# Attention of a two-layer block: keys turned once for three steps and placed by DMA, values of three steps gathered in one bank

## The chip, the cores and the metric

The kernel runs on one core of one Trainium2 chip. The metric is the device time of one execution in microseconds (us), the median of several runs.

## The reference

The whole reference is a stack of four parts over x of shape (4, 512, 256): a state-space scan, a mixture of experts with SiLU, an attention, and a mixture of experts with GELU. Each part is fed a layer norm, and its layer-normed result is added back. The change lies in the third part, the attention with 32 query heads, 8 key heads, head size 8, and rotary position:

```
q = einsum('bsd,ed->bse', x, Wq)   # 32 heads of 8
k = einsum('bsd,ed->bse', x, Wk)   #  8 heads of 8
v = einsum('bsd,ed->bse', x, Wv)   #  8 heads of 8
q, k = rope(q), rope(k)
qg = q.reshape(b, 8, 4, s, 8)
attn = softmax(einsum('bkgqd,bkld->bkgql', qg, k) / sqrt(8))
out = einsum('bkgql,bkld->bkgqd', attn, v)
return einsum('bsd,ed->bse', out, Wo)
```

Everything is float32, so the matrix products are made from parts: a number is split into a high part that TensorE's fast 32-bit format holds and the low rest.

## The kernel before

**Steps.** The attention runs over 32 steps (`NSTEPS`), one for each pair of a batch and a key head. A step has 4 query heads (`GQ`) that share its keys, 512 tokens, and so 4 blocks of 128 tokens (`TB`) by 4 heads: 16 score tiles of 128 x 512 (`NX`). Buffers of a step exist three times (`NU`), and p is the step's number modulo three. The first step and the last four are written out; 27 steps run in a hardware loop of nine rounds of three.

**Operand rows.** A query or key of 8 numbers takes a slot of 32 columns (`SLOT`): its high part, its low part and its high part again in the order that makes the products come out, and two columns for the row's maximum. `rows` builds these for one step on GpSimd: two casts and a subtraction for the keys and the same for the queries, the key row copied four times, once for each head (L1375 to L1386).

**Turning.** TensorE turns the rows (four transposes of 128 x 128 into bank 7, L1558). For the keys of a step (`keys`), ScalarE then copies each head's 32 rows to its own place in the tile KT, which is zero elsewhere, four activations of 32 x 512 (L1665). So head h's keys lie in rows 32h to 32h+31 of KT[:, p, h], and a product with all 128 query rows picks head h alone. For the queries, one copy of 128 x 512 (L1670). When the maxima of a step are known, the queries are turned a second time with the negated maximum in their two columns (`with_max`, L1675).

**Work of a step.** Scores (L1582): 16 matmuls of 512 columns into three banks, each reduced by VectorE to a row maximum (L1710). Then the same product the other way round, with the maximum already subtracted (`transposed`, L1591): 16 matmuls into three other banks, each turned to exponents by ScalarE (L1685). Then `values` (L1600), once for each block k of keys: four matmuls side by side on 32 columns each, each issued in two passes, that add up in bank 6 over the four blocks; a column of ones beside the values gives the sum of the exponents. When a step's last block is in, VectorE copies bank 6 out (`copy_out`, L1724), TensorE turns it back into bank 6 (`output`, L1607), and VectorE divides by the sums: one reciprocal and one multiplication (`normalise`, L1729 and L1732).

**Order.** The order on each engine is written out by hand. TensorE's `step` (L1610) goes over n = 0 to 15: the exponent-side matmul n of this step, a score matmul of the next step or (from n = 9) of the step after, and at fixed n the rest: the previous step's last value group at n = 3, the query turn at n = 5, the output turn at n = 7, value groups of this step at n = 10, 12 and 14, the turn with maxima at n = 11, the turn of the keys of three steps later at n = 15. ScalarE goes over the exponents and puts the four key copies behind exponents 0, 1 and 2 and the query copies behind 5 and 11. VectorE goes over the maxima of the next two steps, with `copy_out` behind the maximum of score 12 and `normalise` behind the maxima of a step. SyncE and its DMA queue have no work in the steps. Engines meet by semaphores that count up.

Of the kernel before, what the change touches and what calls it, by code (L numbers as in the profile page):

```python
# [22 lines left out]
P = 128  # L23
NB, L, D = 4, 512, 256
T = NB * L
NT, TB = T // P, L // P
# [43 lines left out]
def program(nc, a, out, ctx):  # L70
# [1258 lines left out]
    with ExitStack() as s:  # L1329
# [3 lines left out]
        Rk = sb(s, "rk", [P, NSTEPS, TB, HD])  # L1333
# [10 lines left out]
        Ks = sb(s, "k_rows", [P, NU, TB, GQ, SLOT])  # L1344
        Vs = sb(s, "v_rows", [P, NU, TB, SLOT])
        qm_ps, rows_hi_built, rows_built = sem("qm_ps"), sem("rows_hi_built"), sem("rows_built")
        C_qm_ps = NU
# [5 lines left out]
        def row_parts(it, p):  # L1353

            q = of_step(Rq, it).rearrange("p i (h d) -> p i h d", d=HD)
            k = of_step(Rk, it).unsqueeze(2).to_broadcast([P, TB, GQ, HD])
            return q, k, Qs[:, p, :, :, 0:HD], Ks[:, p, :, :, 0:HD]

        def first_rows_hi(it):

            q, k, qhi, khi = row_parts(it, it)
            act.activation(khi.bitcast(F32R), k, ACT.Copy)
            act.activation(Ks[:, it, :, :, 2 * HD:3 * HD].bitcast(F32R), k, ACT.Copy)
# [3 lines left out]
        def rows_lo(eng, it, p):  # L1367

            q, k, qhi, khi = row_parts(it, p)
            eng.wait_ge(rows_hi_built.handle, rows_hi_built.at(it + 1))  # L1370
            take_waits(eng)
            pool.tensor_tensor(Ks[:, p, :, :, HD:2 * HD], k, khi, ALU.subtract)
            pool.tensor_tensor(Qs[:, p, :, :, 2 * HD:3 * HD], q, qhi, ALU.subtract).then_inc(rows_built.handle, 1)

        def rows(eng, it, p):  # L1375
# [4 lines left out]
            q, k, qhi, khi = row_parts(it, p)  # L1380
            pool.memset(Qs[:, p, :, :, M_HI:M_LO + 1], 0.0)  # L1381
            pool.tensor_copy(khi.bitcast(F32R), k)
            pool.tensor_copy(Ks[:, p, :, :, 2 * HD:3 * HD].bitcast(F32R), k)
            pool.tensor_copy(qhi.bitcast(F32R), q)
            pool.tensor_copy(Qs[:, p, :, :, HD:2 * HD].bitcast(F32R), q).then_inc(rows_hi_built.handle, 1)
            rows_lo(eng, it, p)  # L1386


        with ExitStack() as s0:
# [24 lines left out]
            with nc.Block() as block:  # L1414
# [57 lines left out]
                def _(eng):  # L1472
# [3 lines left out]
                    pool.memset(Ks[:, :, :, :, :], 0.0).then_inc(pool_chain.handle, 1)  # L1476
                    eng.wait_ge(pool_chain.handle, pool_chain.next())
                    pool.memset(Vs[:, :, :, :], 0.0).then_inc(pool_chain.handle, 1)
                    eng.wait_ge(pool_chain.handle, pool_chain.next())
                    for p in range(NU):  # L1480
                        pool.memset(Ks[:, p, :, :, M_HI:M_LO + 1], 1.0).then_inc(pool_chain.handle, 1)
                        eng.wait_ge(pool_chain.handle, pool_chain.next())
                    pool.memset(Vs[:, :, :, HD:HD + 1], 1.0).then_inc(row_zeros.handle, 1)
                    for t in range(NT):
# [6 lines left out]
                        if t in BUILD_AFTER:  # L1491
                            rows_lo(eng, BUILD_AFTER.index(t), BUILD_AFTER.index(t))

# [3 lines left out]
        with ExitStack() as s0:  # L1497
# [5 lines left out]
            rec = sb(s0, "rec", [P, TB * GQ])  # L1503
            exp_table = sb(s0, "exp_table", [P, 1])
            names = ("k_ps", "k_ready", "q_ps", "q_ready", "score_ps2", "max_done", "m_hi_ready", "m_ready",
# [412 lines left out]
```

## Time and profile before

| | |
|---|---|
| median of 3 runs | 1483.58 us (1482.78 to 1484.62) |
| the profiled execution | 1482.08 us |
| its span, first to last instruction | 1480.1 us |
| mean granted TensorE clock over the span | 0.873 |
| attention steps, first exponent to last | 686.3 to 1171.7 us |

All rows below come from the one profiled execution. Its time is the span and some 2 us around it. Times in rows count from the start of the span. A timeline row merges neighbouring instructions of one line; its second number is then the length of all of them, and matmuls overlap in the pipeline, so the distance between starts, not the length, says what one costs. PEld is the load of weights into TensorE, which a value group begins with. The clock is 1.00 throughout the attention steps.

### The profile page before, as it was taken

How to read it: one execution, taken by the hardware profiler on the slowest of the kernel's cores; microseconds unless marked ns; L12 is line 12 of the kernel's file. 1: busy time of each engine (PE TensorE's matmuls, PEld its weight loads, DVE VectorE, ACT ScalarE, POOL GpSimd, SP SyncE). 2: the span in 40 equal slices, each digit the busy share in tenths (PEclk: the TensorE clock that was granted, in tenths of full speed). 3: DMA queues.
4: the chain of work that ended last, by engine and by line, in shares of the span. 5: the costliest groups of instructions: out<-in, count | busy, mean ns of one | idle time of the engine just before them, and what ended most of it. 6: DMA issues, size and time to landing. Idle time of an engine off the chain costs nothing. (4 is left out here: it accounts for less than half of the span.)

```text
span 1480.1 us, 20250 instructions
## 1 busy us (share of the span) xinstructions
PE 1069.9 (72%) x5462; PEld 632.6 (43%) x5462; DVE 1033.7 (70%) x1987; ACT 800.6 (54%) x1577; POOL 503.2 (34%) x573
## 2 busy tenths in 40 slices
PE   1738787763358991168999999999999838568830
PEld 0312222221247881064555545545544435467730
DVE  5589999987763554856777777777777375736646
ACT  2746464426514441425777878777787556334422
POOL 4056666653713435361111111111110031524444
PEclk9959999995758996577999999999999967789975
DMA  2000000019002335100000000000000062004334
GB/s 71 0 0 0 1 0 0 0 30 238 12 1 86 122 112 171 36 0 1 1 0 0 0 0 0 0 0 0 0 0 1 1 183 69 0 29 132 128 95 124
DMA packets 51265, 60.99 MB, mean 41 GB/s; under 512 B 7628, under 2 KB 44098, under 8 KB 51202
## 3 DMA queue, kind: packets, MB, share of 16 engines
q1 hardware_dynamic: 43618, 39.49, 8.8%
q0 software_dynamic: 7584, 20.72, 4.7%
q8 instruction: 32, 0.52, 0.1%
q14 instruction: 31, 0.25, 0.1%
HBM read 39.48 MB, written 20.71 MB: 41 GB/s over the span
## 5 line engine op out<-in xcount | busy, mean ns | idle before, releaser
L1710 DVE TENSOR_REDUCE mx<-PS 128x1 f32<-128x512 f32 x512 | 330.8, 684 | 118.6 <-PE PS L1582 118.6
L1685 ACT ACTIVATE probs<-PS 128x512 f32<-128x512 f32 x512 | 285.3, 615 | 103.8 <-PE PS L1591 98.4
L1591 PE MATMUL PS<-qT_max,kT 128*128 128x512 f32 x512 | 232.5, 458 | 14.4 <-ACT probs L1685 12.6
L1582 PE MATMUL PS<-kT,qT 128*128 128x512 f32 x512 | 196.7, 409 | 1.1 <-ACT qT L1670 0.7
L695 POOL TENSOR_TENSOR hC<-h,Cb 128x1024 f32<-128x1024 f32 x64 | 150.5, 2352 | 80.9 <-DVE h L675 79.6
L1591 PEld LDWEIGHTS PS<-qT_max,kT 128*128 128x128 f32 x512 | 96.1, 189 | 162.6 <-ACT probs L1685 153.9
L569 PE MATMUL PS<-hC,ident 128*128 128x512 f32 x256 | 129.5, 629 | 22.5 <-POOL hC L695 21.9
L675 DVE TENSOR_TENSOR_SCAN h<-dA,PS 128x1024 f32<-128x1024 f32 x64 | 145.5, 2275 | 0.0
L1600 PE MATMUL PS<-probs,v_rows 128*32 128x512 f32 x1024 | 136.4, 605 | 2.1 <-DVE o L1732 1.5
L1381 POOL MEMSET q_rows<- 128x32 f32 x30 | 3.9, 128 | 382.1 <-PE PS L1558 381.5
L185 PE MATMUL PS<-ident,YN 128*128 128x128 f32 x128 | 34.7, 448 | 131.8 <-ACT YN L251 131.8
L1582 PEld LDWEIGHTS PS<-kT,qT 128*128 128x128 f32 x512 | 98.9, 194 | 17.3 <-DVE mx L1710 6.7
L631 ACT ACTIVATE dA<-dtT,Aneg 128x511 f32<-128x511 f32 (+1 forms) x128 | 83.8, 711 | 32.9 <-DVE h L675 32.8
L664 DVE TENSOR_TENSOR PS<-PS,uT 128x1024 f32<-128x1024 f32 x64 | 78.9, 1232 | 9.7 <-PE PS L553 6.1
L185 PEld LDWEIGHTS PS<-ident,YN 128*128 128x128 f32 x128 | 18.5, 203 | 147.3 <-ACT YN L251 147.3
L1665 ACT ACTIVATE kT<-PS 32x512 fp32r<-32x512 f32 x128 | 74.9, 585 | 9.3 <-PE PS L1558 6.9
L569 PEld LDWEIGHTS PS<-hC,ident 128*128 128x128 f32 x256 | 45.9, 195 | 78.8 <-POOL hC L695 43.5
L1054 POOL DMA_INDIRECT xg_silu<-xs_silu,gidx_silu x47 | 44.6, 949 | 90.5 <-PE PS L871 58.7
L1054 POOL DMA_INDIRECT xg_gelu<-xs_gelu,gidx_gelu x47 | 44.5, 946 | 84.8 <-PE PS L871 59.6
L553 PE MATMUL PS<-bc_stack,sel 96*128 (+1 forms) x128 | 41.1, 405 | 38.2 <-DVEq L657 26.2
L617 ACT ACTIVATE Cb<-PS 128x512 f32<-128x512 f32 x64 | 37.7, 589 | 29.5 <-PE PS L560 29.5
L233 ACT ACTIVATE mv<-mv 128x4 f32<-128x4 f32 x16 | 3.3, 205 | 91.6 <-DVE mv L133 91.6
(375 smaller groups left out, 2309.9 us busy)
## 6 DMA issues: line engine op xcount, KB each, us to landing
ys_silu<-ty_silu SPq DMA_DIRECT2D x47, 128.0 KB, 1.7
ys_gelu<-ty_gelu SPq DMA_DIRECT2D x47, 128.0 KB, 1.7
w_lo_raw<-in_L_ffn_w SPq DMA_DIRECT2D x2, 1408.0 KB
w_lo_raw<-in_L_ffn_w SPq DMA_DIRECT2D x1, 2816.0 KB
X<-in_L_attn_x SPq DMA_DIRECT2D x4, 512.0 KB, 5.5
x_silu<-X SPq DMA_DIRECT2D x1, 2048.0 KB, 14.9
xs_silu<-YN SPq DMA_DIRECT2D x1, 2048.0 KB, 12.3
X<-x_silu SPq DMA_DIRECT2D x1, 2048.0 KB, 9.3
```

The costliest lines, as they stand in the source:

```text
L569: ins = pe.matmul(PY, ident[:, :], hC[:, u % 4, n, :], start=(g == 0 and n == 0), stop=(g == NPAIR - 1 and n == GN - 1))
L631: ins = act.activation(dA[:, u % 4, n, 1:L], dtT[:, k, tok1], ACT.Exp, scale=Aneg[:, k, g * GN + n:g * GN + n + 1])
L664: dve.tensor_tensor(PD[:, u % 2, :, :], PB, uT[:, u // NPAIR, tok].unsqueeze(1).to_broadcast([P, GN, L]), ALU.mult)\
L675: dve.tensor_tensor_scan(h[:, u % 2, :, :].rearrange("p n l -> p (n l)"), dA[:, u % 4, :, :].rearrange("p n l -> p (n l)"), PD[:, u % 2, : ...
L695: pool.tensor_tensor(hC[:, u % 4, :, :], h[:, u % 2, :, :], Cb[:, g, :, :], ALU.mult)\
L1054: pool.indirect_dma_start(out=XG[:, g % 4, :], out_offset=None, in_=xs[:, :], in_offset=bass.IndirectOffsetOnAxis(ap=gidx[:, g:g + 1], axi ...
L1582: pe.matmul(PS[:, (NX * p + c) % MB, :], QT[:, p, i * P:(i + 1) * P], KT[:, p, h, :], start=True, stop=True).then_inc(s_ps.handle, 1)
L1591: pe.matmul(PS[:, SB0 + (NX * p + n) % SB, :], KT[:, p, h, k * P:(k + 1) * P], QM[:, p, :], start=True, stop=True)\
L1600: ins = pe.matmul(PS[h * SLOT:(h + 1) * SLOT, 6, :], Vs[:, p, k, :], PT[:, (TB * p + k) % PB_, h, :], start=k == 0, stop=k == TB - 1, tile ...
L1665: act.activation(KT[r, p, h, :], PS[r, 7, :], ACT.Copy).then_inc(k_ready.handle, 1)
L1685: act.activation(PT[:, (TB * p + k) % PB_, h, :], PS[:, SB0 + (NX * p + n) % SB, :], ACT.Exp, scale=float(HD) ** -0.5).then_inc(p_ready.ha ...
L1710: dve.tensor_reduce(mx[:, p, c:c + 1], PS[:, (NX * p + c) % MB, :], AX.X, ALU.max).then_inc(max_done.handle, 1)
```

## The change

Keys are built, turned and copied once for a group of three steps. The key tile on GpSimd's side holds the three steps' slots beside each other (96 columns, no copies for the heads); `key_rows` builds it in three operations. TensorE turns it once, at the end of a step with p = 0, and one ScalarE copy of 96 x 512 puts it into a new tile KS. From there SyncE issues, for each step, four DMA transfers of 32 rows of 2 KB, one into each head's place in KT, once the step that used this KT before is over; the first score matmul of a step waits for them.

Each step's value rows keep their 9 columns (8 values and the one) at a place of their own in the 32 columns, zero elsewhere, so the value products of three steps add up in bank 6 without meeting. Copy, output turn and reciprocal then come once for three steps, in the step with p = 0 behind them, with one multiplication for each of the three steps. The last group has two steps. Before the first step, the queries of steps 0 and 1 are turned one right after the other.

```diff
-        Rk = sb(s, "rk", [P, NSTEPS, TB, HD])
+        Rk = sb(s, "rk", [P, NSTEPS + 1, TB, HD])
...
-        Ks = sb(s, "k_rows", [P, NU, TB, GQ, SLOT])
+        Ks = sb(s, "k_rows", [P, TB, NU, SLOT])
+        KS = sb(s, "k_turned", [NU * SLOT, L])
...
-            k = of_step(Rk, it).unsqueeze(2).to_broadcast([P, TB, GQ, HD])
-            return q, k, Qs[:, p, :, :, 0:HD], Ks[:, p, :, :, 0:HD]
+            return q, Qs[:, p, :, :, 0:HD]
...
-            act.activation(khi.bitcast(F32R), k, ACT.Copy)
-            act.activation(Ks[:, it, :, :, 2 * HD:3 * HD].bitcast(F32R), k, ACT.Copy)
...
-            pool.tensor_tensor(Ks[:, p, :, :, HD:2 * HD], k, khi, ALU.subtract)
...
-            pool.tensor_copy(khi.bitcast(F32R), k)
-            pool.tensor_copy(Ks[:, p, :, :, 2 * HD:3 * HD].bitcast(F32R), k)
...
+        def key_rows(eng, grp, first, count=NU):
+
+            if not (isinstance(grp, int) and grp == 0):
+                eng.wait_ge(k_ps.handle, k_ps.at(grp))
+                take_waits(eng)
+            k = Rk[:, first:first + count, :, :] if isinstance(first, int) else Rk[:, bass.ds(first, count), :, :]
+            k = k.rearrange("p j i d -> p i j d")
+            hi = Ks[:, :, 0:count, 0:HD]
+            pool.tensor_copy(hi.bitcast(F32R), k)
+            pool.tensor_copy(Ks[:, :, 0:count, 2 * HD:3 * HD].bitcast(F32R), k).then_inc(k_hi_built.handle, 1)
+            eng.wait_ge(k_hi_built.handle, k_hi_built.at(grp + 1))
+            take_waits(eng)
+            pool.tensor_tensor(Ks[:, :, 0:count, HD:2 * HD], k, hi, ALU.subtract).then_inc(k_built.handle, 1)
...
+                        if t == BUILD_AFTER[0]:
+                            key_rows(eng, 0, 0)
...
-            rec = sb(s0, "rec", [P, TB * GQ])
+            rec = sb(s0, "rec", [P, NU, TB * GQ])
...
-                        pool.tensor_copy(Vs[:, p, :, 0:HD], of_step(V, it)).then_inc(v_built.handle, 1)
...
+                        pool.tensor_copy(Vs[:, p, :, VW * p:VW * p + HD], of_step(V, it)).then_inc(v_built.handle, 1)
...
+                        if p == 0 and group_exists(grp + 1):
+                            key_rows(eng, grp + 1, it + NU, group_size(grp + 1))
...
+                @block.sync
+                def _(eng):
+                    def place(it, p, grp):
+                        eng.wait_ge(k_ready.handle, k_ready.at(grp + 1))
+                        eng.wait_ge(st_ps.handle, st_ps.at(NX * (it - NU + 1) + C_st))
+                        for h in range(GQ):
+                            eng.dma_start(KT[h * SLOT:(h + 1) * SLOT, p, h, :].bitcast(F32), KS[p * SLOT:(p + 1) * SLOT, :]).then_inc(k_placed[p].handle, 16)
+
+                    all_steps(eng, place)
...
-                    def keys(it, p):
+                    def keys(grp, last_max):
+                        eng.wait_ge(k_built.handle, k_built.at(grp + 1))
+                        if last_max is not None:
+                            eng.wait_ge(qm_ready.handle, qm_ready.at(last_max + 1 + C_qm))
+                        for i in range(TB):
+                            ins = pe.transpose(PS[0:NU * SLOT, 7, i * P:(i + 1) * P], Ks[:, i, :, :].rearrange("p j r -> p (j r)"), ident[:, :])
+                        ins.then_inc(k_ps.handle, 1)
+
+                    def queries(it, p, grp_keys):
                         eng.wait_ge(rows_built.handle, rows_built.at(it + 1))
-                        eng.wait_ge(qm_ready.handle, qm_ready.at(it - 1 + C_qm))
-                        turn(Ks, p, k_ps)
-
-                    def queries(it, p):
-                        eng.wait_ge(k_ready.handle, k_ready.at(GQ * (it + 1)))
+                        eng.wait_ge(k_ready.handle, k_ready.at(grp_keys + 1))
+                        if not (isinstance(it, int) and it < 2):
+                            eng.wait_ge(qm_ready.handle, qm_ready.at(it - 1 + C_qm))
+                        else:
+                            eng.wait_ge(q_ready.handle, q_ready.at(it))
                         turn(Qs, p, q_ps)
...
+                            eng.wait_ge(k_placed[p].handle, k_placed[p].at(16 * GQ * (grp + 1)))
...
-                            eng.wait_ge(o_done.handle, o_done.at(it + C_o))
+                            if p == 0:
+                                eng.wait_ge(o_done.handle, o_done.at(grp + C_o))
+                        last = p == NU - 1 or (isinstance(it, int) and it == NSTEPS - 1)
                         for h in range(GQ):
                             ins = pe.matmul(PS[h * SLOT:(h + 1) * SLOT, 6, :], Vs[:, p, k, :], PT[:, (TB * p + k) % PB_, h, :],
-                                            start=k == 0, stop=k == TB - 1, tile_position=(0, h * SLOT))
+                                            start=k == 0 and p == 0, stop=k == TB - 1 and last, tile_position=(0, h * SLOT))
...
-                                queries(it + 2, p2)
-                            if n == 7 and exists(it, -1):
-                                output(it - 1)
+                                queries(it + 2, p2, grp + 1 if p > 0 and group_exists(grp + 1) else grp)
+                            if n == 7 and exists(it, -1) and p == 0:
+                                output(grp - 1)
...
-                            if n == NX - 1 and exists(it, 3):
-                                keys(it + 3, p)
-
-                    keys(0, 0)
-                    queries(0, 0)
-                    eng.wait_ge(q_ready.handle, q_ready.at(1))
+                            if n == NX - 1 and p == 0 and group_exists(grp + 1):
+                                keys(grp + 1, it + 1 if next1 else None)
+
+                    keys(0, None)
+                    queries(0, 0, 0)
+                    queries(1, 1, 0)
                     for c in range(NX):
-                        scores(0, 0, c)
-                        if c == 2:
-                            keys(1, 1)
-                        if c == 6:
-                            queries(1, 1)
+                        scores(0, 0, c, 0)
                     with_max(0, 0)
...
-                    def keys(it, p, h):
-                        if h == 0:
-                            eng.wait_ge(k_ps.handle, k_ps.at(it + 1))
-                            eng.wait_ge(st_ps.handle, st_ps.at(NX * (it - NU + 1) + C_st))
-                        r = slice(h * SLOT, (h + 1) * SLOT)
-                        act.activation(KT[r, p, h, :], PS[r, 7, :], ACT.Copy).then_inc(k_ready.handle, 1)
+                    def keys(grp):
+                        eng.wait_ge(k_ps.handle, k_ps.at(grp + 1))
+                        if not (isinstance(grp, int) and grp == 0):
+                            eng.wait_ge(k_placed[NU - 1].handle, k_placed[NU - 1].at(16 * GQ * grp))
+                        act.activation(KS[:, :], PS[0:NU * SLOT, 7, :], ACT.Copy).then_inc(k_ready.handle, 1)
...
-                            if exists(it, 2):
-                                for h in {0: (0, 1), 1: (2,), 2: (3,)}.get(n, ()):
-                                    keys(it + 2, p2, h)
...
+                            if n == NX - 1 and p == 0 and group_exists(grp + 1):
+                                keys(grp + 1)
...
+                    def normalise(grp, first, count=NU):
+                        eng.wait_ge(o_ps.handle, o_ps.at(grp + 1 + C_ops))
+                        out_ = PS[:, 6, :].rearrange("p (n r) -> p n r", r=SLOT)[:, :, 0:count * VW].rearrange("p n (j d) -> p j n d", d=VW)
+                        dve.reciprocal(rec[:, 0:count, :], out_[:, :, :, HD]).then_inc(rec_ready.handle, 1)
+                        eng.wait_ge(rec_ready.handle, rec_ready.at(grp + 1))
+                        for j in range(count):
+                            to = O[:, :, first + j, :] if isinstance(first, int) else O[:, :, bass.ds(first + j, 1), :].rearrange("p i s n -> p (i s) n")
+                            ins = dve.tensor_tensor(to.rearrange("p i (h d) -> p i h d", d=HD), out_[:, j, :, 0:HD].rearrange("p (i h) d -> p i h d", h=GQ),
+                                                    rec[:, j, :].rearrange("p (i h) -> p i h", h=GQ).unsqueeze(3).to_broadcast([P, TB, GQ, HD]), ALU.mult)
+                        ins.then_inc(o_done.handle, 1)
...
+                            if c == NX // 2 + 4 and exists(it, -1) and p == 0:
+                                copy_out(grp - 1, it)
...
+                        if exists(it, -1) and p == 0:
+                            normalise(grp - 1, it - NU)
```

## Rows read from the trace of the kernel before

**Rows 1.** The page: span and number of instructions.
```profile
span 1480.1 us, 20250 instructions
```

**Rows 2.** Window, length; busy us (instructions) of PE, PEld, DVE, ACT, POOL; clock; DMA share, GB/s.
```profile
686.00:1172.00 486.00, 469.51 (x2508) 241.37 (x2506) 360.44 (x651) 377.78 (x693) 61.00 (x228) 1.00 0.00 0
```

**Rows 3.** Who waited for whom, 700 to 1150 us: total, times, longest.
```profile
POOL q_rows L1381 <- PE PS L1558: 351.2, 27, 13.1
...
PE PS L1591 <- ACT probs L1685: 12.1, 29, 0.4
...
PEld PS L1558 <- ACT kT L1665: 9.2, 29, 0.3
```

**Rows 4.** Timeline of one step: start, length, engine, line, operation, tiles, count, idle time before.
```profile
904.12 1.19 ACT L1665 ACTIVATE kT<-PS 32x512 fp32r<-32x512 f32 x2
...
905.06 0.16 PEld L1600 LDWEIGHTS PS<-probs,v_rows 128*32 128x32 f32 x8 [0.35 <-issue]
...
906.39 0.40 PE L1582 MATMUL PS<-kT,qT 128*128 128x512 f32 x1
...
907.21 0.19 PEld L1591 LDWEIGHTS PS<-qT_max,kT 128*128 128x128 f32 x1 [0.86 <-ACT probs L1685]
...
907.80 1.58 ACT L1685 ACTIVATE probs<-PS 128x512 f32<-128x512 f32 x3
...
911.78 0.16 PEld L1600 LDWEIGHTS PS<-probs,v_rows 128*32 128x32 f32 x8 [0.37 <-issue]
...
916.47 0.16 PEld L1600 LDWEIGHTS PS<-probs,v_rows 128*32 128x32 f32 x8 [0.36 <-ACT probs L1685]
...
918.03 0.60 PE L1558 MATMUL PS<-ident,k_rows 128*128 128x128 f32 x4
...
918.70 0.40 PE L1582 MATMUL PS<-kT,qT 128*128 128x512 f32 x1
...
920.10 0.40 PE L1582 MATMUL PS<-kT,qT 128*128 128x512 f32 x1
...
920.42 0.16 PEld L1600 LDWEIGHTS PS<-probs,v_rows 128*32 128x32 f32 x8 [0.35 <-issue]
```

**Rows 5.** Timeline of step 30, which turns no keys and no queries.
```profile
1150.02 0.16 PEld L1600 LDWEIGHTS PS<-probs,v_rows 128*32 128x32 f32 x8 [0.25 <-issue]
...
1152.98 1.87 DVE L1710 TENSOR_REDUCE mx<-PS 128x1 f32<-128x512 f32 x3
...
1155.49 0.29 DVE L1732 TENSOR_TENSOR o<-PS,rec 128x128 f32<-128x128 f32 x1
...
1155.93 1.06 PE L1600 MATMUL PS<-probs,v_rows 128*32 128x512 f32 x8 [1.46 <-DVE o L1732]
```

**Rows 6.** Timeline ahead of the steps, and the first value group of step 1.
```profile
666.13 2.43 ACT L1665 ACTIVATE kT<-PS 32x512 fp32r<-32x512 f32 x4 [4.31 <-PE PS L1558]
...
670.46 1.62 PE L1582 MATMUL PS<-kT,qT 128*128 128x512 f32 x3 [0.73 <-ACT qT L1670]
...
682.54 0.18 DVE L1716 TENSOR_SCALAR q_rows<-mx 128x16 fp32r<-128x16 f32 x1
...
705.65 0.16 PEld L1600 LDWEIGHTS PS<-probs,v_rows 128*32 128x32 f32 x8 [0.35 <-issue]
```

**Rows 7.** DMA issues: engine, operation, count, KB each, median us from issue to landing.
```profile
ys_silu<-ty_silu SPq DMA_DIRECT2D x47, 128.0 KB, 1.7
...
wqkvo_raw<-in_L_attn_Wk SPq DMA_DIRECT2D x1, 64.0 KB, 8.5
wqkvo_raw<-in_L_attn_Wv SPq DMA_DIRECT2D x1, 64.0 KB, 8.2
```

**Rows 8.** Timeline of SyncE's queue: three issues in a row, and two 64 KB loads.
```profile
6.68 1.36 SPq L353 DMA_DIRECT2D bbc<-in_L_attn_b_xproj  x3
...
564.34 0.92 SPq L1402 DMA_DIRECT2D wqkvo_raw<-in_L_attn_Wk  x1
565.30 0.59 SPq L1403 DMA_DIRECT2D wqkvo_raw<-in_L_attn_Wv  x1
```

More of the change, by code:

```diff
@@ L1516, in all_steps @@
             def all_steps(eng, step):
-                step(0, 0)
+                step(0, 0, 0)
                 rounds = (NSTEPS - 3) // NU
@@ L1521, in all_steps, with group_size, group_exists @@
                     for p in range(1, NU + 1):
-                        step(r * NU + p, p % NU)
+                        step(r * NU + p, p % NU, r + p // NU)
                 for it in range(rounds * NU + 1, NSTEPS):
-                    step(it, it % NU)
+                    step(it, it % NU, it // NU)
+            def group_size(grp):
+                return min(NU, NSTEPS - NU * grp) if isinstance(grp, int) else NU
+            def group_exists(grp):
+                return not isinstance(grp, int) or grp * NU < NSTEPS
             def exists(it, ahead):
@@ L1574, in with_max, with scores @@
                         turn(Qs, p, qm_ps)
-                    def scores(it, p, c):
+                    def scores(it, p, c, grp):
                         i, h = c // GQ, c % GQ
@@ L1608, in output, with step @@
                         ins.then_inc(o_ps.handle, 1)
-                    def step(it, p):
+                    def step(it, p, grp):
                         p1, p2, before = (p + 1) % NU, (p + 2) % NU, (p - 1) % NU
@@ L1692, in step @@
                                 with_max(it + 1, p1)
+                            if n == NX - 1 and p == 0 and group_exists(grp + 1):
+                                keys(grp + 1)
+                    keys(0)
                     for it in range(2):
-                        for h in range(GQ):
-                            keys(it, it, h)
                         queries(it, it)
@@ L1737, in step @@
+                    def step(it, p, grp):
                         p1, p2 = (p + 1) % NU, (p + 2) % NU
@@ L1756, in _ @@
                     all_steps(eng, step)
-                    copy_out(NSTEPS - 1)
-                    normalise(NSTEPS - 1)
+                    last = (NSTEPS - 1) // NU
+                    copy_out(last, NSTEPS)
+                    normalise(last, last * NU, group_size(last))
         with ExitStack() as s0:
```

70 lines of the change are left out of this document (30 added, 40 removed).

## The prediction

> **What bounds the kernel now.** I read the page first: one profiled execution has a span of 1480.1 us [rows 1] and took 1482.08 us, 1.98 more than its span and 1.5 less than the median of the runs, 1483.58. Everything that the diff touches lies in the attention part, so next came the busy times of that stretch: TensorE is busy 469.5 of 486 us at full granted clock (1.00), ScalarE 378, VectorE 360, GpSimd 61, and the DMA engines do nothing [rows 2]. A busy matmul here is longer than its place in the pipeline, so 469.5 doesn't say that TensorE is full. The waits tell who holds it up: TensorE waits for ScalarE's exponents and for its key copies, while GpSimd sits 351 us waiting for TensorE [rows 3]. The timeline of one step shows where.
>
> I call the value groups of a step V0 to V3 (the call `values` for block k; V3 is issued in the next step). From V3 at 905.06 to the next V3 at 920.42 is one step, 15.36 us [rows 4]. Its parts, start to start:
> - a 512-column score or exponent-side matmul: 918.70 to 920.10 covers six, 0.233 each;
> - a value group: what it adds before it (920.42 - 920.10 - 0.233 = 0.09) and after it (906.39 - 905.06 - 0.233 = 1.10), together 1.18;
> - a turn of four blocks: 918.70 - 918.03 - 0.233 = 0.44.
>
> A step has 32 such matmuls, 4 value groups and 4 turns (keys, queries, output, queries with maximum): 7.46 + 4.72 + 1.76 = 13.94. So 1.42 us of 15.36 are pauses, and the rows place them: V0 to V2 takes 4.69, its parts (8 matmuls, 2 groups, 1 turn) 4.66; V2 to V3 takes 3.95, its parts 3.95; V3 to V0 takes 6.72, its parts (14 matmuls, 1 group, 2 turns) 5.32. The pause is all between V3 and V0, 1.40 us, and there ScalarE has four key copies on hand: from 904.12 to 907.80 it does four copies and only two exponents, and TensorE stands until 907.21 for one of them [rows 4]. Key copies run 0.60 apart (1.19 - 0.59), exponents 0.49 ((1.58 - 0.60) / 2). TensorE's order, with ScalarE's key copies inside V3 to V0, sets the pace.
>
> **The change part by part.** The step index modulo three is p; a group is three steps that begin with p = 0.
>
> Key copies. Four copies of 0.60 per step go, one copy of 96 rows per group comes, after the last exponent of a p = 0 step. What then limits V3 to V0? TensorE's pair of matmuls takes 0.466 and ScalarE's exponent 0.49, with three banks between them and the query copy among them: the ninth exponent-side matmul needs the bank of exponent 6. That exponent is the fourth ScalarE instruction from st4, whose result is there about 1.5 after V3, so it ends near 1.5 + 3 x 0.49 + 0.60 = 3.57, and TensorE arrives at 1.33 + 8 x 0.233 + 0.44 = 3.63. That is nearly a tie; I put 0.15 of pause, between 0 and 0.5. VectorE's 16 maxima at 0.60 (three in 1.87, [rows 5]) make 9.6 a step and do not bind. The group's copy waits for its turn, and exponent 0 stands behind it; TensorE needs that exponent only three pairs later, so it costs nothing, 0.3 per group without that cover.
>
> Turns. A step with p = 1 or 2 loses the key turn and the output turn, 0.88. Its work is 13.94 - 0.88 + 0.15 = 13.2. Turning 96 instead of 128 columns I price alike (0.33 if it went by columns).
>
> Output. In a p = 0 step the copy, the turn and the normalise are still there, and the normalise has three multiplications instead of one. Step 30 shows what that means where ScalarE has no key copies: V0 waited 1.46 us for the normalise of VectorE, whose multiplication began 5.47 after V3 (1155.49 - 1150.02), lasted 0.29, and V0 began 0.15 after its end [rows 5]. With three: 5.47 + 3 x 0.29 + 0.15 = 6.49 from V3 to V0 (6.3 if they overlap as much as the maxima do, 6.9 if each pays 0.15 of its own for its address in a register). All of TensorE's step is queued behind that wait. So where the ScalarE stall goes, VectorE is late next: V0 to V3 stays 4.69 + 3.95 = 8.64, and a p = 0 step takes 15.13, against 15.36.
>
> Placement. SyncE now moves keys to the heads, four transfers of 64 KB per step, and the first score of a step waits for them; every later matmul stands behind that wait. SyncE has nothing else here, and no DMA runs [rows 2]. Release is the end of the step three before, or for p = 0 the group's copy. In a step after p = 2 the release is about 1.5 after V2 and the score comes 7.5 after V2 (V3 at 3.95 - 0.44, then 1.33 + 9 x 0.233 + 0.44 + 0.15): 6.0 of cover. With the output turn in between it is 6.4; where the keys come from the group's copy (turn 1.6, 0.60 to its end, copy 0.60 after V2: released at 2.8) it is 5.2. The price: issues 0.45 apart (three in 1.36, [rows 8]) and 1.7 from issue to landing for 128 KB [rows 7] make 3.1; one after another they would be 6.8. Two 64 KB loads issued at 564.34 and 565.30 landed 8.5 and 8.2 later, 0.66 apart [rows 7, 8], though each was 8 us under way, so transfers of one queue overlap. I take 1.7 + 3 x 0.66 = 3.7, hidden under 5.2.
> The Trainium skill, SBUF — State Buffer, section The DMA setup-cost knee, says that every transfer pays about 2 us however small, and the section Can I just issue two DMAs to hit both halves? that two at once serialise. By both, as an estimate from that page, four would take 8.0 and the kernel about 1488; the 0.66 between the two landings speaks against adding up the whole latency; the first rival below works the rule out from rows.
>
> GpSimd builds the keys of a group in three operations instead of nine; it waits 13 us a step for TensorE [rows 3], so the gain and the new wait for the group's turn are both nothing, and the rows of later steps behind that wait have a step to spare.
>
> The sum. From V3 of step 1 to V3 of step 30 are 29 steps, 1150.02 - 705.65 = 444.4 us [rows 5, 6]: 20 with p = 1 or 2, 9 with p = 0. After: 20 x 13.2 + 9 x 15.13 = 400.2, 44.2 less. Ahead of the steps the four key copies of 2.43 and the second step's, which now interrupt the first 16 maxima, go: first score to last maximum is 12.1 us (670.46 to 682.54) against 0.8 (half of what the first three scores take, 1.62) + 16 x 0.60 = 10.4, and the first score starts no earlier, as query turns and the placement take the room; a key turn before step 0 goes too. I count 2.0, between 0 and 3. Behind step 30, three more multiplications on VectorE (two in step 30, one at the end) against one output turn: 0.5 lost. Together 44.2 + 2.0 - 0.5 = 45.7, so 1482.08 - 45.7 = 1436.4 for an execution like the profiled one, and with the 1.5 to the median 1438. Its own range: 1430 (no pause left, multiplications overlapped, 3 ahead) to 1450 (0.5 pause, 0.15 more per multiplication, nothing ahead).
>
> **The rivals.**
> - Placement partly exposed: four transfers one after another, 6.8. It exceeds the covers 6.0, 6.4 and 5.2 by 0.8, 0.4 and 1.6; the 0.4 vanishes in the wait for the normalise. 2.4 per group times 29 / 3 is 23: 1461. For it, no row shows four transfers between tiles on the chip; against it, the overlapping landings.
> - ScalarE's stall stays, because the exponents alone hold TensorE between V3 and V0. Then p = 1 and 2 save only 0.88 (14.48) and p = 0 nothing: 20 x 14.48 + 9 x 15.36 = 427.8, 16.6 less, with the rest 18: 1466. For it, the near tie above; against it, in step 30 the wait named is VectorE's, not ScalarE's [rows 5].
> - Slower: the placement as a whole takes longer than the cover gives back. From 7.8 us on the loss per group (1.8 + 0.2 + 2.6 = 4.6, after the 1.2 that the normalise hides in p = 0) eats the 45 gained. At 8.5, what a 64 KB load needed from issue to landing [rows 7], it is 2.5 + 0.9 + 3.3 = 6.7, times 29 / 3 = 65: 1503. For it, that row; against it, those loads stood behind the 2 MB load of X, and here the queue is empty.
>
> **How the numbers follow.** Forecast 0.70, exposed placement 0.10, ScalarE's stall 0.10, slower 0.06, and 0.04 for a mixture that ends within 0.2% (some 3 us, about what a measurement of this kernel can tell from no change). Faster is 0.90, same 0.04, slower 0.06. The predicted time is the forecast's, 1438; the range 1430 to 1463 takes in the exposed placement and leaves out the last three, 0.20.
>
> **What would show it.** Right: V3 to V0 near 5.1 in p = 1 and 2 and near 6.5 in p = 0, with V0 waiting for the normalise in the latter alone; steps of 13.2, 13.2 and 15.1; ScalarE no longer named by exponent-side matmuls between V3 and V0 for more than 0.2 us; no wait of a first score for SyncE's queue; landings under 4 us after the first issue. Wrong: scores that wait for a DMA, a VectorE wait in all steps, or V3 to V0 still above 6 in p = 1 and 2.

## The result and the profile after

The changed kernel takes 1445.23 us (median of 4 runs, 1444.86 to 1447.04) against 1483.18 in the same comparison, a ratio of 0.9747 with a 95% interval from 0.9735 to 0.976. The forecast was 1438 us, with a range of 1430 to 1463. The profiled execution took 1444.86 us, its span is 1443.0, against 1480.1 [rows 1].

The stretch of [rows 2] in the changed kernel, with the same columns. ScalarE is busy 49 us less and TensorE 19 less, though the stretch now reaches some 37 us further into what follows the attention part; and the DMA engines, idle before, now work.
```profile
686.00:1172.00 486.00, 450.83 (x2483) 244.19 (x2481) 362.24 (x681) 328.75 (x626) 49.61 (x179) 0.99 0.09 23
```
The waits of the changed kernel between 700 and 1110 us (columns as in [rows 3]). TensorE waits for a normalise nine times, once per group of three steps, at most 1.2 us; there was no such row in the loop before. No first score waits for SyncE's queue.
```profile
POOL q_rows L1380 <- PE PS L1594: 302.3, 27, 13.4
...
PEld PS L1636 <- ACT probs L1726: 104.0, 138, 0.8
...
POOL k_rows L1393 <- PE PS L1602: 30.1, 9, 3.4
...
PE PS L1647 <- DVE o L1772: 11.1, 9, 1.2
...
PEld PS L1627 <- DVE mx L1749: 5.2, 28, 0.2
```
Its timeline, first ahead of the steps, then a step with p = 2 (V3 at 886.17, V0 at 891.40), then one with p = 0 (V3 at 899.62, V0 at 906.25) and the group's key copy at its end (columns as in [rows 4]):
```profile
670.52 9.51 PE L1627 MATMUL PS<-kT,qT 128*128 128x512 f32 x16 [0.94 <-ACT qT L1711]
671.33 9.66 DVE L1749 TENSOR_REDUCE mx<-PS 128x1 f32<-128x512 f32 x16 [9.93 <-PE PS L1627]
...
884.16 2.41 SPq L1580 DMA_DIRECT2D kT<-k_turned  x4
...
886.17 0.16 PEld L1647 LDWEIGHTS PS<-probs,v_rows 128*32 128x32 f32 x8 [0.24 <-issue]
...
888.91 0.60 ACT L1711 ACTIVATE qT<-PS 128x512 fp32r<-128x512 f32 x1
...
889.40 2.55 ACT L1726 ACTIVATE probs<-PS 128x512 f32<-128x512 f32 x5
...
890.04 0.19 PEld L1636 LDWEIGHTS PS<-qT_max,kT 128*128 128x128 f32 x1 [0.53 <-ACT probs L1726]
...
891.40 0.16 PEld L1647 LDWEIGHTS PS<-probs,v_rows 128*32 128x32 f32 x8 [0.36 <-issue]
...
899.62 0.16 PEld L1647 LDWEIGHTS PS<-probs,v_rows 128*32 128x32 f32 x8 [0.24 <-issue]
...
904.82 0.45 DVE L1768 RECIPROCAL rec<-PS 128x48 f32<-128x48 f32 x1
905.41 0.69 DVE L1772 TENSOR_TENSOR o<-PS,rec 128x128 f32 x3
...
906.25 1.07 PE L1647 MATMUL PS<-probs,v_rows 128*32 128x512 f32 x8 [1.23 <-DVE o L1772]
...
913.21 0.59 ACT L1706 ACTIVATE k_turned<-PS 96x512 f32<-96x512 f32 x1
...
914.37 0.19 PEld L1636 LDWEIGHTS PS<-qT_max,kT 128*128 128x128 f32 x1 [0.32 <-ACT probs L1726]
```
The placement in the DMA issues (columns as in [rows 7]); before, the steps issued none.
```profile
kT<-k_turned SPq DMA_DIRECT2D x128, 64.0 KB, 2.0
```

Reading the starts of the value groups (their loads of weights) off such timelines gives one table for all kernels, in us. V3 to V0 belongs to the step of its V0; the loop is the stretch from the V3 issued in step 1 to the V3 issued in step 30, 29 steps. "Both of these" is the output copied and the query turn early. V0 to V2 is 4.66 to 4.72 in the loop's steps of all of these.

| kernel | V3-V0, p=1,2 | V3-V0, p=0 | V2-V3, p=1,2 | V2-V3, p=0 | loop us | median us |
|---|---|---|---|---|---|---|
| before | 6.71 | 6.71 | 3.95 | 3.95 | 444.4 | 1483.2 |
| changed | 5.24 | 6.60 | 3.54 | 4.11 | 407.7 | 1445.2 |
| keys alone | 6.01 | 6.01 | 3.54 | 4.11 | 418.0 | 1454.1 |
| values alone | 6.70 | 7.14 | 3.95 | 3.95 | 448.2 | 1488.8 |
| one key copy | 6.01 | 6.01 | 3.95 | 3.95 | 424.8 | 1465.2 |
| output copied | 5.25 | 5.33 | 3.54 | 4.11 | 396.1 | 1431.6 |
| query turn early | 4.73 | 6.60 | 3.98 | 4.55 | 410.1 | 1449.1 |
| both of these | 4.73 | 5.33 | 3.97 | 4.56 | 398.3 | 1435.0 |

The 37.1 us between the spans are 36.7 in the loop and 2.2 ahead of it (703.41 against 705.65, [rows 6]), less 1.9 behind it.

### The profile page after: what moved, and what is told of

The parts are those of the page before. It is cut to its first block and busy times, and to the rows that moved or that the text cites. A ratio compares the mean times of both kernels' runs of the same rounds, so it can differ in the third digit from the quotient of the medians.

```text
span 1443.0 us, 19896 instructions
## 1 busy us (share of the span) xinstructions
PE 1035.2 (72%) x5294; PEld 621.2 (43%) x5294; DVE 1014.5 (70%) x1945; ACT 731.0 (51%) x1456; POOL 483.8 (34%) x515
## 5 line engine op out<-in xcount | busy, mean ns | idle before, releaser
L1749 DVE TENSOR_REDUCE mx<-PS 128x1 f32<-128x512 f32 x512 | 326.3, 684 | 101.1 <-PE PS L1627 98.4
L1726 ACT ACTIVATE probs<-PS 128x512 f32<-128x512 f32 x512 | 277.8, 602 | 131.3 <-PE PS L1636 127.9
L1636 PE MATMUL PS<-qT_max,kT 128*128 128x512 f32 x512 | 223.4, 442 | 2.9 <-ACT qT_max L1716 0.7
L1213 DVE TENSOR_TENSOR txl_gelu<-PS,txh_gelu 128x256 fp32r<-128x256 f32 x47 | 19.9, 424 | 36.2 <-ACT txh_gelu L1014 35.9
```

The costliest lines, as they stand in the source:

```text
L1636: pe.matmul(PS[:, SB0 + (NX * p + n) % SB, :], KT[:, p, h, k * P:(k + 1) * P], QM[:, p, :], start=True, stop=True)\
L1726: act.activation(PT[:, (TB * p + k) % PB_, h, :], PS[:, SB0 + (NX * p + n) % SB, :], ACT.Exp, scale=float(HD) ** -0.5).then_inc(p_ready.ha ...
L1749: dve.tensor_reduce(mx[:, p, c:c + 1], PS[:, (NX * p + c) % MB, :], AX.X, ALU.max).then_inc(max_done.handle, 1)
```

## The experiments

Theory: before, ScalarE's four key copies make the pause between V3 and V0; without them the saved turns count in full on TensorE with p = 1 and 2, while with p = 0 VectorE's normalise takes the pause's place. Rivals: the turns carry the gain by themselves; the placement is near its edge.

### The two halves, and ScalarE's copies alone

**Keys alone** (value products, output turn and normalise every step):
```diff
-                            if n == 7 and exists(it, -1) and p == 0:
-                                output(grp - 1)
+                            if n == 7 and exists(it, -1):
+                                output(it - 1)
```
with the same for `values`, `copy_out`, `normalise` and the value rows.

> The key half alone: keys of three steps turned together and placed by DMA; value products, output turn and normalise every step as in the kernel before. Theory (ScalarE's four key copies made the pause between V3 and V0; without them VectorE's normalise is late next, as in step 30 of before, 5.88 from V3 to V0): V3 to V0 5.9 in every step, V0 to V2 4.7, V2 to V3 3.55 where the key turn is gone and 4.1 where it stands. So 20 steps of 14.2 and 9 of 14.7, 416 against 444 us, 28 saved, with 2.2 ahead of the steps about 1453 us. Rival A (the saved turns carry the gain): this half saves a key turn of 0.44 in 20 steps and 2.2 ahead, 1472 us, and V3 to V0 stays 6.7. Rival B (both halves are needed, since the normalise takes over at once): V3 to V0 only to 6.5, 1470 us.

Measured: 1454.09 us, 0.9823 (0.98 to 0.9846). V3 to V0 is 6.01 in every step, steps are 14.24 and 14.81. The wait of V0 in its timeline:
```profile
889.04 0.16 PEld L1643 LDWEIGHTS PS<-probs,v_rows 128*32 128x32 f32 x8 [0.24 <-issue]
...
892.28 2.69 ACT L1722 ACTIVATE probs<-PS 128x512 f32<-128x512 f32 x5
...
894.64 0.29 DVE L1767 TENSOR_TENSOR o<-PS,rec 128x128 f32 x1
...
895.08 1.06 PE L1643 MATMUL PS<-probs,v_rows 128*32 128x512 f32 x8 [0.64 <-ACT probs L1722]
```
The label names ScalarE, since its fifth exponent of that row ends at 894.97; but V0 needs only the step's first four exponents, and these were done before 892.28. What ends at 894.93 and is needed is the multiplication, and V0 starts 0.15 behind it, as in [rows 5]. The changed kernel bears this out: where a step has no normalise, V3 to V0 is 0.77 shorter (5.24), of which the missing output turn is 0.44. The copied output below tests the same wait in the steps with p = 0.

**Values alone** (one bank, one output turn and one normalise per group; key turns and four copies as before):
```diff
+                            if p == 0:
+                                eng.wait_ge(o_done.handle, o_done.at(grp + C_o))
...
+                            if n == 7 and exists(it, -1) and p == 0:
+                                output(grp - 1)
```


> The value half alone: one bank, one output turn and one normalise per three steps; key turns and ScalarE's four key copies per step as before. Theory (the path between V3 and V0 runs through ScalarE's copies there, so a turn taken off TensorE only lengthens its wait): V3 to V0 stays 6.5 to 6.7 in all steps, 0 to 4 us saved, 1479 to 1483 us. Rival A (the turns carry the gain): 20 output turns of 0.44 go, 8.8 us, 1474 us, V3 to V0 6.3 in steps with p = 1 and 2. Rival C (the three multiplications at once cost more than they save): slower, up to 9 x 0.6 us, 1488 us.

Measured: 1488.75 us, 1.0044 (1.0027 to 1.0061), slower than before: 3.8 us in the loop, the rest behind it, where part of it is a stretch at a granted clock of 0.64 behind step 30's wait (1160 to 1164 us). 20 output turns of 0.44 went and V3 to V0 stayed at 6.70: with ScalarE's copies in place a turn less on TensorE buys nothing. With p = 0 the three multiplications end after ScalarE's pause and add 0.43:
```profile
928.53 0.69 DVE L1746 TENSOR_TENSOR o<-PS,rec 128x128 f32 x3
...
929.27 1.06 PE L1613 MATMUL PS<-probs,v_rows 128*32 128x512 f32 x8 [0.37 <-DVE o L1746]
```
Rival A falls; that this half would lose, and by how much, only rival C had said. The theory had overlooked that a normalise one reciprocal and two multiplications longer passes the pause.

**One key copy** of four, in the kernel before:
```diff
-                                for h in {0: (0, 1), 1: (2,), 2: (3,)}.get(n, ()):
+                                for h in {0: (0,)}.get(n, ()):
```


> The kernel before with one of ScalarE's four key copies per step; the keys of the other three heads are left out from the third step on. Key turns, output turns and normalise stand as before, no DMA is added. Theory: 1.8 us of ScalarE's time go from between V3 and V0, TensorE's own work there is 5.3 and the normalise ends at 5.9, so V3 to V0 falls from 6.71 to 5.9 and a step from 15.34 to 14.5; 29 x 0.8 = 23 us and about 1 ahead of the steps, 1459 us. Rival A (TensorE's own work or the turns): V3 to V0 stays, at most 2 us ahead of the steps, 1481 us.

Measured: 1465.23 us, 0.9888 (0.987 to 0.9906); V3 to V0 6.01, a step 14.67, the loop 19.6 shorter (expected 5.9, 14.5 and 23). No turn was removed, so the 0.70 per step is ScalarE's copies alone. The gain stops at the same 6.01 as with the keys alone, and V0 again starts 0.15 behind the end of the multiplication (917.22), whatever its label says:
```profile
916.93 0.29 DVE L1732 TENSOR_TENSOR o<-PS,rec 128x128 f32 x1
...
917.37 1.06 PE L1600 MATMUL PS<-probs,v_rows 128*32 128x512 f32 x8 [0.64 <-ACT probs L1685]
```

The halves don't add: 27.6 saved and about 7 lost make 21, both together save 38 (in the loop 26.4 saved, 3.8 lost, and 36.7 together). From keys alone to the changed kernel the loop loses 20 x 0.77 (6.01 to 5.24) and gains 9 x 0.59 (6.01 to 6.60): 10.1, and 418.0 - 407.7 = 10.3 was measured. The values half pays only where the keys half has removed the copies, because it then takes both the output turn and the normalise's wait out of two steps in three.

### The placement

Each transfer three times, and in another run twice; the surplus goes to a tile that nobody reads, ahead of the four:
```diff
+                        for c in range(2):
+                            for h in range(GQ):
+                                eng.dma_start(K2[h * SLOT:(h + 1) * SLOT, p, c, :], KS[p * SLOT:(p + 1) * SLOT, :]).then_inc(k_placed[p].handle, 16)
```


> The changed kernel with each placement transfer issued three times: two of the three go to a tile that nobody reads, ahead of the four to the heads; the first score of a step waits for all twelve. Theory (issues 0.60 apart, landing 2.0 after the issue, cover from the release to the first score 6.2 for p = 1, about 7.0 and the 1.2 of the normalise's wait for p = 2, 5.4 for p = 0): twelve take 11 x 0.60 + 2.0 = 8.6, exposed by 2.4 + 0.4 + 3.2 = 6.0 per group, 58 us more, about 1503 us, with first scores that wait for SyncE's queue. Rival D (the placement has slack far beyond this, transfers overlap with their issue): 1445 to 1450 us. Rival E (transfers one after another, 2 us each): twelve take 24 us, over 17 us more per step, above 1900 us.

Measured: 1577.29 us, 1.0643 (1.0625 to 1.0661), 132 us above the changed kernel instead of 58. In a p = 1 step the first issue is at 931.42 and the score starts at 940.42, 9.0 us for twelve, as 11 x 0.62 + 2.2; the wait is 3.51 (expected 3.2):
```profile
931.42 4.94 SPq L1582 DMA_DIRECT2D k_unused<-k_turned  x8
936.40 2.50 SPq L1584 DMA_DIRECT2D kT<-k_turned  x4
...
940.42 1.21 PE L1631 MATMUL PS<-kT,qT 128*128 128x512 f32 x2 [3.51 <-DMA kT<-k_turned]
...
942.42 1.94 PE L1651 MATMUL PS<-probs,v_rows 128*32 128x512 f32 x8
```
So the transfers came out as expected, and their price did not. The waits themselves are longer than priced: in a group of the loop 3.50 (p = 1), 2.70 (p = 2) and 2.64 (p = 0), of which 1.23 stands in place of the wait for the normalise. Over the 29 steps they add up to 87 us, less 11 for the normalise 76, where 58 were expected. The loop grew by 127 (534.7 against 407.7). The windows of TensorE (length, busy, granted clock, DMA share, GB/s) show where the other 50 can come from:
```profile
926.00:935.00 9.00, 9.00 (x53) 1.00 0.12 29
935.00:940.00 5.00, 1.82 (x8) 0.88 0.44 105
940.00:945.00 5.00, 4.58 (x14) 0.50 0.00 0
...
959.00:963.00 4.00, 3.77 (x13) 0.57 0.00 0
```
After the 3.5 us without matmuls the clock was granted at 0.50, the 1.2 GHz of its two levels, and a value group took 1.94 where it takes 1.06 in the changed kernel. V0 to V1 grew from 2.55 to 4.06 in that step. Behind the 2.70 us wait of the next step the clock was 0.57 and V0 to V1 grew to 3.30. But behind the 2.64 us of the step with p = 0, nearly as long, it stayed at 1.00 (977.2 to 990 us) and V0 to V1 is 2.56:
```profile
977.22 0.72 PE L1631 MATMUL PS<-kT,qT 128*128 128x512 f32 x2 [2.64 <-DMA kT<-k_turned]
```
So a wait cost its length and, in two steps of three, a slow stretch behind it; its length alone did not decide which. That the slow stretches make all of the other 50 us is taken from the difference.

By the Trainium skill, SBUF — State Buffer, section The DMA setup-cost knee, a transfer pays about 2 us however small; the trace agrees, as the 64 KB transfers here landed 2.0 after their issue in the median. By the Trainium skill, SBUF — State Buffer, section Can I just issue two DMAs to hit both halves?, two at once serialise; if that is taken to hold for the 2 us as well, an estimate for twelve is 24 us. They took 9.0, so on this queue the 2 us overlap.

> The changed kernel with each placement transfer issued twice, the first four to a tile that nobody reads. From the run with twelve transfers (last landing 9.0 after the first issue: 11 x 0.62 + 2.2) eight take 7 x 0.62 + 2.2 = 6.5. Theory (cover 6.2 for p = 1, 5.4 for p = 0, about 8 for p = 2): exposed by 0.3 + 1.1 per group, 9.7 x 1.4 = 14 us, about 1459 us if so short a wait leaves the clock at 1.00, and 10 to 20 us more if the granted clock falls after it as it did with twelve. Rival D (slack beyond this): 1445 to 1447 us.

Measured: 1466.47 us, 0.9887 (0.9869 to 0.9905), 21 above the changed kernel. V3 to V0 is 6.48 and 5.67 with p = 1 and 2, 1.24 and 0.43 more, 6.60 with p = 0: 1.67 per group (expected 1.4), 16 of the 21 us. The wait is short:
```profile
932.88 0.73 PE L1631 MATMUL PS<-kT,qT 128*128 128x512 f32 x2 [0.97 <-DMA kT<-k_turned]
```
and the granted clock behind it, 935 to 940 us, is 1.00. In the tightest step eight transfers come 1.24 us too late; four end 4 x 0.62 = 2.5 us sooner, so the changed kernel's placement is hidden with about 1.2 us to spare. In step 1 alone, where the wait was 1.93 and V3 to V0 7.44, V0 to V1 took 4.12 at a granted clock of 0.59 (712.3 to 716.4 us), as behind the long waits of the other run.

### What holds the steps of the changed kernel

**Output copied**: ScalarE copies bank 6 to SBUF, the values wait for that copy, and VectorE normalises from it later.
```diff
-                                eng.wait_ge(o_done.handle, o_done.at(grp + C_o))
+                                eng.wait_ge(o_copied.handle, o_copied.at(grp + 1))
...
+                        act.activation(OS[:, :], PS[:, 6, :], ACT.Copy).then_inc(o_copied.handle, 1)
...
+                            if c == 4 and exists(it, -1) and p == 0:
+                                normalise(grp - 1, it - NU)
```


> The changed kernel, but ScalarE copies bank 6 to SBUF after its eighth exponent of a p = 0 step and the values wait for this copy; VectorE normalises from the copy later, behind the fifth maximum of the step after next. Theory (in p = 0 steps VectorE's normalise alone holds V0): the last score before V0 ends at 904.95 in the changed kernel's trace, so V3 to V0 falls from 6.60 to 5.4, a p = 0 step from 15.42 to 14.2, 9 x 1.2 = 11 us saved, about 1434 us; the other steps stay at 13.45. Rival F (ScalarE is as late there, its exponents hold V0 anyway): V3 to V0 not under 6.2, 1441 us or more. Rival G (the later normalise delays the maxima, TensorE pays in V0 to V3): what is gained in V3 to V0 comes back there, 1445 us.

Measured: 1431.55 us, 0.9659 (0.9645 to 0.9673) against before, faster than the changed kernel's 0.9747 (0.9735 to 0.976). V3 to V0 with p = 0 fell from 6.60 to 5.33 (expected 5.4), the step from 15.42 to 14.12, the loop by 11.5 (expected 11). V0 at 898.80 comes 0.5 behind the end of the copy, with no normalise ahead of it; 5.33 is what TensorE's own work there adds up to (14 matmuls, a value group and two turns, 5.32):
```profile
893.48 0.16 PEld L1648 LDWEIGHTS PS<-probs,v_rows 128*32 128x32 f32 x8 [0.24 <-issue]
...
897.67 0.62 ACT L1707 ACTIVATE o_rows<-PS 128x512 f32<-128x512 f32 x1
...
898.80 0.16 PEld L1648 LDWEIGHTS PS<-probs,v_rows 128*32 128x32 f32 x8 [0.24 <-ACT probs L1733]
```
So the normalise was what held p = 0, and the maxima did not pay for its move.

**Query turn early**, ahead of V3, its copy in ScalarE's idle 1.0 us; first on the changed kernel, then on the one with the output copied:
```diff
+                            if n == 3 and next2:
+                                queries(it + 2, p2, grp + 1 if p > 0 and group_exists(grp + 1) else grp)
                             if n == 3 and exists(it, -1):
                                 values(it - 1, before, TB - 1, grp)
-                            if n == 5 and next2:
-                                queries(it + 2, p2, grp + 1 if p > 0 and group_exists(grp + 1) else grp)
```


> The changed kernel with the query turn ahead of V3 instead of two exponent-side matmuls behind it, and ScalarE's query copy behind the fourth exponent, in the 1.0 us in which ScalarE waits for TensorE. Theory (the 0.3 of pause left between V3 and V0 with p = 1 and 2 is ScalarE's query copy among exponents): V2 to V3 grows by the turn's 0.44, V3 to V0 falls from 5.24 to 4.5, the step from 13.45 to 13.15, 20 x 0.3 = 6 saved; with p = 0 the normalise still ends 6.6 after V3, so that step grows by 0.44, 9 x 0.44 = 4: together about 1443 us. Rival H (the exponents' own pace of 0.49 against 0.466 makes the pause): p = 1 and 2 stay at 13.45, p = 0 grows, 1449 us.

> Both edits at once: bank 6 freed by ScalarE's copy, query turn ahead of V3. Theory: their gains add and the 0.44 that the early turn costs with p = 0 is no loss when V0 no longer waits for VectorE: steps of 13.15 and about 14.1, 20 x 0.3 + 9 x 1.3 = 18 saved, about 1427 us. Rival (both edits fill ScalarE in the same place, or VectorE is the next bound with 16 maxima of 0.60): 1434 us or more.

Measured: 1449.12 us, 0.9774 (0.9756 to 0.9793), and 1435.03 us, 0.9674 (0.9657 to 0.9691). Steps with p = 1 and 2 fell only from 13.45 to 13.38, and p = 0 grew by 0.44, as expected on the changed kernel; with the output copied it grew by 0.44 too (14.12 to 14.56), where no loss was expected. So neither gains. The parts of V3 to V0 are now 4.44 and 4.73 was measured: most of the pause stayed. With the turn ahead of V3 its trace names two waits there, 0.30 for an exponent (893.83) and 0.29 for a maximum (894.89).

**Value group later** by one matmul, on the kernel with the output copied (`n == 3` to `n == 4` for V3, `n == 7` to `n == 8` for the output turn).

> The kernel with ScalarE's copy of bank 6, and V3 one exponent-side matmul later (behind the fifth instead of the fourth; the output turn, its copies and the wait move with it by one), so that six pairs instead of seven stand without a value group between V3 and V0. Theory (the 0.36 of pause with p = 1 and 2 builds up pair by pair, because TensorE's pair takes 0.466 and what feeds it takes 0.49 to 0.60): one pair less behind V3, its 0.466 goes to V2 to V3, where no pause stands; V3 to V0 falls from 5.25 to 4.65, V2 to V3 grows from 3.53 to 4.0; steps of 13.3 with p = 1 and 2, 20 x 0.12 = 2.5 saved, about 1429 us. Rival (the pause has another cause, the sum of the stretch stays): 1431.5 us.

Measured: 1437.55 us, 0.9675 (0.9652 to 0.9697); steps of 13.58 with p = 1 and 2, 0.12 longer instead of shorter, which neither the theory nor the rival had: V2 to V3 took 4.13, 0.13 more than the pair that came to it, and V3 to V0 4.74 to 4.78, shorter by just the pair. So the 0.35 of pause behind V3 does not build up pair by pair. The query copy starts one pair sooner (2.27 after V3 instead of 2.74), and the wait behind it is the same (0.54 at 887.77).

**Half the maxima**, **half the exponents**, on the changed kernel (the column slices `0:L // 2`), and half the exponents with the query turn early:

> The changed kernel with maxima over the first half of each score row alone (the other half is left out). Theory P (the pause of 0.36 that p = 1 and 2 keep between V3 and V0 is ScalarE's: exponents 0.49 apart against pairs of 0.466, and the query copy): V3 to V0 stays 5.24 there. Rival Q (VectorE's maxima, 0.60 against 0.466 with three banks between them): it falls to 4.9, steps to 13.1. With p = 0 both say that the normalise comes earlier, as three maxima of 0.60 stand ahead of it and it begins about 0.9 sooner: V3 to V0 from 6.60 to 5.7, 9 x 0.9 = 8 us. Theory P: about 1437 us; rival Q: about 1430 us.

> The changed kernel with ScalarE's exponents over the first half of the columns alone in the loop's 27 steps (the other half is left out). Theory P: ScalarE's pace no longer holds TensorE between V3 and V0, V3 to V0 falls from 5.24 to 4.9 with p = 1 and 2, steps of 13.1; with p = 0 the normalise still holds V0 at 6.60: 18 x 0.34 = 6 saved, about 1439 us. Rival Q (VectorE's maxima make the pause): V3 to V0 stays 5.24, 1445 us.

> The changed kernel with the query turn ahead of V3 and ScalarE's query copy behind the fourth exponent, and with exponents over the first half of the columns alone in the loop's 27 steps (the other half is left out). Alone, the early query turn left V3 to V0 at 4.73 with p = 1 and 2, 0.29 above its parts (13 matmuls' worth of 0.233 in 14, one value group 1.18: 4.44), and the halved exponents 5.02, 0.14 above theirs (4.88). Theory P (two causes, both ScalarE's, lie over each other: its exponents' pace and its query copy): with both gone V3 to V0 is 4.45 to 4.5, V2 to V3 3.97, steps of 13.1 with p = 1 and 2; with p = 0 the normalise still ends 6.6 after V3; about 1445 us. Rival Q (VectorE's maxima, 0.60 against 0.466, hold TensorE once ScalarE doesn't): V3 to V0 stays 4.65 or more, 1448 us.

Measured, half the maxima: 1429.57 us, 0.9626 (0.9604 to 0.9648); V3 to V0 stays 5.24 with p = 1 and 2, as theory P says, and falls to 5.77 with p = 0, where three shorter maxima stand ahead of the normalise. It came out below theory P's 1437 because the 16 maxima ahead of the steps, halved too, bring V3 of step 1 6.4 us forward (697.02), and step 30's V3 to V0 falls as well, by 1.05 to 5.43.

Half the exponents: 1441.76 us, 0.9707 (0.9686 to 0.9728); V3 to V0 is 5.02 with p = 1 and 2, so 0.22 of the 0.36 pause go. The trace shows which exponent it is (V3 at 885.21):
```profile
885.21 0.16 PEld L1647 LDWEIGHTS PS<-probs,v_rows 128*32 128x32 f32 x8 [0.24 <-ACT probs L1727]
...
887.95 0.60 ACT L1711 ACTIVATE qT<-PS 128x512 fp32r<-128x512 f32 x1 [0.36 <-PE PS L1594]
...
888.44 1.35 ACT L1727 ACTIVATE probs<-PS 128x256 f32<-128x256 f32 x4
...
888.87 0.19 PEld L1636 LDWEIGHTS PS<-qT_max,kT 128*128 128x128 f32 x1 [0.33 <-ACT probs L1727]
```
The query copy starts 2.74 after V3 here and in the changed kernel (888.91 - 886.17), although the exponents ahead of it are shorter here: it waits for TensorE's query turn. Exponent 6 starts 0.49 behind it in both, and TensorE waits for that exponent. Halving takes it from 0.60 to 0.38, which is the 0.22. So the pause is the chain of query turn, query copy and exponent 6, not ScalarE's pace over many exponents: of theory P the query copy holds, the 0.49 against 0.466 does not. V2 to V3 with p = 0 is 3.95 instead of 4.11 with halved exponents; before, with the key turn there too but the copies behind exponent 0, it was 3.95 as well, so the 0.15 come from the group's key copy ahead of that exponent.

Half the exponents with the query turn early: 1448.69 us, 0.9757 (0.9731 to 0.9783); V3 to V0 is 4.73 again, as rival Q says. There the steps wait for VectorE:
```profile
893.37 0.19 PEld L1627 LDWEIGHTS PS<-kT,qT 128*128 128x128 f32 x1 [0.33 <-DVE mx L1750]
893.96 0.19 PEld L1627 LDWEIGHTS PS<-kT,qT 128*128 128x128 f32 x1 [0.30 <-DVE mx L1750]
```
In the changed kernel's own order the pause is behind the query copy; with the copy out of that place VectorE's maxima, 0.60 against a pair of 0.466, allow nearly as little. The last is read from these labels alone: no run halves the maxima in that order.

## Where the prediction held and where it missed, point by point

- **The pause between V3 and V0 is ScalarE's key copies.** Shown by one copy of four (6.71 to 6.01) and by values alone (no gain while the copies stand).
- **p = 1 and 2.** Put at 13.2, measured 13.45; V3 to V0 5.24 where 5.03 was worked out. The mechanism held, and so did the place: TensorE waits at the matmul that needs the bank of exponent 6. The step that failed is the size of the term "0.15 of pause": it is 0.36. The sum let that exponent end 3.57 after V3, with the query copy right behind two exponents, at 2.48. The copy waits for the query turn and starts at 2.74 (888.91 - 886.17), so exponent 6, 0.49 behind it and 0.60 long, ends at 3.83; the load of weights follows at 3.87 (890.04) and its matmul later still, where the sum had no time for that hand-over. The sign "ScalarE no longer named for more than 0.2 us" failed with it: that load names ScalarE with 0.53. The term is 20 x 0.21 = 4 us; V2 to V3 (3.54 for 3.51) and rounding make it 20 x 0.25 = 5.
- **p = 0.** Put at 15.13, measured 15.42. V0 does wait for VectorE, as the copied output shows. The sum 5.47 + 0.87 + 0.15 missed in its parts, which nearly cancel: the multiplications begin 5.79 after V3 (905.41 - 899.62), 0.20 of that because the reciprocal over 48 columns takes 0.45 instead of 0.25, and three of them take 0.69, not 0.87; V3 to V0 came to 6.60 for 6.49. "The group's copy costs nothing" failed: exponent 0 stands behind it and TensorE waits at 914.37; V2 to V3 is 4.11 for 3.95, 0.15 per group, and with halved exponents it is 3.95. 9 x 0.29 = 2.6 us.
- **Placement.** Hidden, as forecast. Issues were 0.60 apart for the 0.66 that went into the sum, and landings 2.0 after the issue for 1.7; 3 x 0.60 + 2.0 = 3.8 against 3.7. The rival with the exposed placement falls: no first score waits, and even twelve transfers overlapped. The slower rival falls with it; its price at 8.5 us, 1503, was too low: by the same sum 9.0 would make about 1517, and the twelve transfers of 9.0 made 1577. It left out the stretches at a lower granted clock behind long waits.
- **GpSimd.** The key rows wait up to 3.4 us for the group's turn, nine times, and no engine waits for GpSimd: nothing, as forecast.
- **ScalarE's stall stays** (1466): V3 to V0 would have stayed at 6.7 less the turns; it is 5.24.
- **Ahead and behind.** 2.2 saved ahead (2.0 forecast): the 16 maxima run in one go, 9.66. Behind, 1.9 lost for 0.5: 0.6 in step 30's V3 to V0 (6.48 for the 5.88 of [rows 5]); the other 1.3 lies behind the last value group, a stretch of 307.7 us before, 309.0 here and 308.0 to 310.8 in the experiments. With one key copy, whose code there is that of before, it took 309.7, so the 1.3 is not shown to be the change's.

The sum: 5.0 + 2.6 in the loop and 1.4 behind it, less 0.2 ahead, make 8.8, against the 8.5 us between the 1436.4 worked out for an execution like the profiled one and its 1444.86.

## What to carry to other kernels

When a stall on one engine goes, price what is late next for each kind of step by itself: here two steps in three went to TensorE's own work and the third to VectorE, and the half of the change that looked like the smaller gain lost time alone and paid 10 us behind the other half. Work that frees a buffer for the next matmul needs only a copy on its path; the rest of the normalise can follow later, which was worth some 13 us more. A near tie between two engines is worth working out link by link: what the slower chain itself waits for, here a turn on TensorE, and each hand-over belong in the sum.

## What the chip showed beside that

- Behind waits of 3.5 and 2.7 us for a DMA TensorE's granted clock fell (0.50 in 940 to 945 us, 0.57 in 959 to 963 us), behind one of 2.64 us it stayed at 1.00. With eight transfers it stayed at 1.00 behind 0.97 us and was 0.59 behind the 1.93 us of step 1. Net waits of 76 us lengthened the loop by 127.
- 64 KB transfers between tiles on SyncE's queue are issued 0.60 to 0.62 apart and land 2.0 us after their issue in the median, with four, eight or twelve in a row.
- An exponent of 128 x 512 takes ScalarE 0.60 and one of 128 x 256 0.38; the query copies shown or named above (888.91, 887.95 and 886.63) began 0.11 to 0.12 behind the end of the turn on TensorE that they read.
